# A graph network on one core: the message sum kept in its PSUM bank, four banks for it, and the gather buffer released at the add

### What does this kernel compute?

```python
edge_index = jnp.stack([src, dst])
x = _layernorm(x + _L0_gnn_ref(x, attn_l, attn_r, src, dst), axis=-1)
x = _layernorm(x + _L1_gnn_ref(x, edge_index, edge_attr_16, msg_w, msg_b, upd_w, upd_b), axis=-1)

def _L1_gnn_ref(x, edge_index, edge_attr, msg_w, msg_b, upd_w, upd_b):
    src = edge_index[0]
    dst = edge_index[1]
    for l in range(3):
        m_in = jnp.concatenate([x[dst], x[src], edge_attr], axis=1)
        m = jax.nn.relu(m_in @ msg_w[l] + msg_b[l])
        agg = jax.ops.segment_sum(m, dst, num_segments=n)
        u_in = jnp.concatenate([x, agg], axis=1)
        x = jax.nn.relu(u_in @ upd_w[l] + upd_b[l])
    return x
```

### Which lines change?

The add writes its sum into the PSUM bank instead of the rows, and all four passes that make the parts take it from there (the rest pass writes it back there too). So that a bank can be held that long, `pre_bank` has four banks (2, 3, 6, 7) in place of two, and PE waits for the low part of the same half one loop pass ago. POOL now waits for the add of the half that held its slot.

```diff
--- before.py
+++ after.py
@@ -208,7 +208,7 @@
             return ps[:, pair % 2, 0:256].bitcast(BF16)
 
         def pre_bank(half):
-            return ps[:, 2 + half % 2, :].rearrange("p (t d) -> p t d", d=D)
+            return ps[:, (2, 3, 6, 7)[half % 4], :].rearrange("p (t d) -> p t d", d=D)
 
         def agg_slot(tile):
             return ps[:, 4 + tile % 4 // 2, 256 * (tile % 2):256 * (tile % 2) + 256].rearrange(
@@ -504,7 +504,7 @@
                                 pool.wait_ge(s_idx[b], g * 16 + (16 * ITERS + 16))
                             if not first:
 
-                                pool.wait_ge(s_lo[2 * b + h], g)
+                                pool.wait_ge(s_add, held(pool, g * 4 + (2 * b + h - 3)))
                             if h == 0 or not first:
                                 hold_waits(pool, s_past[0])
                             gather(rows, q_table, b, h * H, h * H + H, s_rows[b][h])
@@ -653,13 +653,11 @@
             def edge(layer):
                 def part_hi(g4, q):
                     act.wait_ge(s_add, g4 + (q + 1))
-                    nc.scalar.activation(msg[:, q % 2, 0, :, :], rows[:, q // 2 % 2, q % 2 * H:q % 2 * H + H, :],
-                                         ACT.Relu).then_inc(s_hi, 1)
+                    nc.scalar.activation(msg[:, q % 2, 0, :, :], pre_bank(q), ACT.Relu).then_inc(s_hi, 1)
 
                 def part_mid(g4, q):
                     act.wait_ge(s_rest, g4 + (q + 1))
-                    nc.scalar.copy(msg[:, q % 2, 1, :, :], rows[:, q // 2 % 2, q % 2 * H:q % 2 * H + H, :]
-                                   ).then_inc(s_mid, 1)
+                    nc.scalar.copy(msg[:, q % 2, 1, :, :], pre_bank(q)).then_inc(s_mid, 1)
 
                 def halves(i, first):
                     g = held(act, layer * ITERS + i)
@@ -903,8 +901,8 @@
                                 sums(g, g32, q - 2, 2 * k, 2 * k + 2, start=first and q == 2)
                             if k == 0 and h == 0:
                                 pe.wait_ge(s_edge[b], g * 16 + 16)
-                            if k == 0 and (not first or q >= 2):
-                                pe.wait_ge(s_add, g4 + (q - 1))
+                            if k == 0 and not first:
+                                pe.wait_ge(s_lo[q], g)
                             pe.wait_ge(s_tc, g16 + (p + 1))
                             for tt in range(2):
                                 t = 2 * k + tt
@@ -1280,13 +1278,13 @@
                         v.tensor_tensor(a, a, agg_slot(tau)[:, :, 0:D], ALU.add).then_inc(s_acc, 1)
 
                 def rest(g4, q):
-                    m = rows[:, q // 2 % 2, q % 2 * H:q % 2 * H + H, :]
+                    m = pre_bank(q)
                     dve.wait_ge(s_hi, g4 + (q + 1))
                     v.scalar_tensor_tensor(m, m, 0.0, msg[:, q % 2, 0, :, :], ALU.max, ALU.subtract
                                            ).then_inc(s_rest, 1)
 
                 def low(g4, q):
-                    m = rows[:, q // 2 % 2, q % 2 * H:q % 2 * H + H, :]
+                    m = pre_bank(q)
                     dve.wait_ge(s_mid, g4 + (q + 1))
                     v.tensor_tensor(msg[:, q % 2, 2, :, :], m, msg[:, q % 2, 1, :, :], ALU.subtract
                                     ).then_inc(s_lo[q % 4], 1)
@@ -1313,8 +1311,8 @@
                             prepare(q + 1, nxt, t, t + 1)
                         dve.wait_ge(s_pre, g16 + 4 * (q + 1))
                         dve.wait_ge(s_rows[b][h], g * 128 + 128)
-                        m = rows[:, b, h * H:h * H + H, :]
-                        v.tensor_tensor(m, m, pre_bank(q), ALU.add).then_inc(s_add, 1)
+                        v.tensor_tensor(pre_bank(q), rows[:, b, h * H:h * H + H, :], pre_bank(q), ALU.add
+                                        ).then_inc(s_add, 1)
 
 
                 for u in range(GU):
```

### Where does the old version spend its time?

The page is one execution under the profiler, slowest core; times in us unless marked ns, Lnnn a source line. Parts: engine busy times, 40 slices in busy tenths (PEclk is TensorE's granted clock), DMA queues, the critical chain, the costliest instruction groups (busy, mean ns, idle before and its releaser), DMA issues.

```text
span 9264.2 us, 305137 instructions
## 1 busy us (share of the span) xinstructions
PE 6756.1 (73%) x103650; PEld 5661.0 (61%) x103650; DVE 6335.3 (68%) x24530; ACT 3147.4 (34%) x7253; POOL 6769.3 (73%) x6813
## 2 busy tenths in 40 slices
PE   3444444444488888888888888888878888888887
PEld 2343333333367776777657777777766776777775
DVE  7777777767766666666666666666666666666666
ACT  3334334433333333333333333333324333333333
POOL 6777777777367777777757777777776777777773
PEclk8666666666666666666776666666667667666667
DMA  3111111111111111111111111111111111111111
GB/s 66 40 39 40 40 39 39 39 40 39 39 38 36 35 36 36 35 35 36 35 36 36 35 36 36 35 35 36 35 32 41 35 36 35 35 35 36 36 35 46
DMA packets 423383, 349.00 MB, mean 38 GB/s; under 512 B 243053, under 2 KB 301325, under 8 KB 423055
## 3 DMA queue, kind: packets, MB, share of 16 engines
q0 software_dynamic: 212992, 220.23, 11.7%
q1 hardware_dynamic: 210319, 127.86, 5.2%
HBM read 307.59 MB, written 40.00 MB: 38 GB/s over the span
## 4 chain that ended last, share of the span: by engine, by line
POOL 66%; issue 25%; DVE 4%; PE 3%; DMA 2%; DVEq 1%; POOLq 0%; ACT 0%; SPq 0%; ACTq 0%
POOL rows_raw L456 66%; DMA rows_raw<-x_ext,idx 1%; PE ps L828 1%; PE ps L814 1%; DVE shared L1017 1%; PE ps L801 1%; DVEq L1354 1%; PE ps L731 1%; DMA idx<-in_src_cols 0%; DVE fwd L1064 0%; DVE x_t_raw L1069 0%; POOLq L322 0%; DVE p_raw L1008 0%; DVE shared L997 0%; POOLq L1349 0%
## 5 line engine op out<-in xcount | busy, mean ns | idle before, releaser
L456 POOL DMA_INDIRECT rows_raw<-q_table,idx x4992 | 4870.4, 976 | 1549.3 <-issue 1520.5
L1280 DVE TENSOR_TENSOR agg_raw<-agg_raw,ps 128x128 f32 x4992 | 1403.2, 281 | 1352.1 <-PE ps L876 794.2
L913 PE MATMUL ps<-w_e,edge_f 51*128 51x64 bf16 x14976 | 1550.2, 221 | 1019.1 <-ACT hot_t L678 1011.9
L917 PE MATMUL ps<-shared,hot_t 128*128 128x64 bf16 x29952 | 2245.9, 225 | 0.0
L456 POOL DMA_INDIRECT rows_raw<-x_ext,idx x1664 | 1812.4, 1089 | 582.2 <-issue 530.4
L876 PE MATMUL ps<-shared 128*128 128x64 bf16 x29952 | 1823.2, 226 | 21.5 <-DVE agg_raw L1280 20.4
L917 PEld LDWEIGHTS ps<-shared,hot_t 128*128 128x128 bf16 x29952 | 1527.2, 116 | 379.2
L913 PEld LDWEIGHTS ps<-w_e,edge_f 51*128 51x128 bf16 x14976 | 834.2, 107 | 1442.3 <-ACT hot_t L678 1098.7
L876 PEld LDWEIGHTS ps<-shared 128*128 128x128 bf16 x29952 | 1648.0, 123 | 24.4 <-DVE agg_raw L1280 24.1
L678 ACT COPY hot_t<-ps 128x512 bf16<-128x512 bf16 x2496 | 1376.6, 580 | 652.3 <-PE ps L892 645.4
L1269 DVE TENSOR_SCALAR shared<-iota,relc 128x256 bf16<-128x256 bf16 x5016 | 1470.9, 293 | 0.0
(11 more groups left out here) (164 smaller groups left out, 5260.2 us busy)
## 6 DMA issues: line engine op xcount, KB each, us to landing
rows_raw<-q_table,idx POOLq DMA_INDIRECT x4992
edge_f<-e_parts SPq DMA_DIRECT2D x312, 192.0 KB
rows_raw<-x_ext,idx POOLq DMA_INDIRECT x1664
e_parts<-x_t_raw SPq DMA_DIRECT2D x104, 192.0 KB, 2.1
x_t_raw<-in_edge_t SPq DMA_DIRECT2D x104, 128.0 KB
q_table<-shared SPq DMA_DIRECT2D x75, 128.0 KB, 2.0
idx<-in_src_cols SPq DMA_DIRECT2D x416, 8.0 KB
x_ext<-xs_t SPq DMA_DIRECT2D x2, 1617.0 KB, 21.0
```

The costliest lines, as they stand in the source:

```text
L456: nc.gpsimd.indirect_dma_start(dest[:, b, t, :], None, table, IndirectOffsetOnAxis(ap=idx[:, b, t:t + 1], axis=0)).then_inc(s, 16)
L913: nc.tensor.matmul(o, edge_f[0:KE, b, h * H + t, :], w_e3[0:KE, s, :], start=(s == 0), stop=False)
L917: last = nc.tensor.matmul(o, hot_t[:, p % 2, tt, j * PART:(j + 1) * PART], win[:, H * (q % 2) + t, j * PW + s * D:j * PW + (s + 1) * D], s ...
L1280: v.tensor_tensor(a, a, agg_slot(tau)[:, :, 0:D], ALU.add).then_inc(s_acc, 1)
```

### How long did it take before?

| | before |
|---|---|
| median of 3 runs | 9282.65 us (9276.76 to 9285.06) |
| profiled execution, span | 9264.2 us |
| POOL busy | 6769.3 us (73%) |
| PE busy | 6756.1 us (73%) |
| DVE busy | 6335.3 us (68%) |
| ACT busy | 3147.4 us (34%) |
| chain that ended last: POOL, issue | 66%, 25% |
| gathers of the message layers (4992) | 4870.4 us busy, 976 ns each |

### What was expected?

POOL's gather queue was taken to bound the edge stage. The earlier release and four banks were worth 0, and last passes exposed at layer ends under 2 us: 9282.65 + 0 + 1 = about 9284 us, range 9266 to 9308.

### Faster or slower?

The edit saved 1.2% of the run time.

The changed kernel took 9174.69 us (median of 4 runs, 9164.23 to 9181.27) against 9279.7 us (now the median of 4 runs): a ratio of 0.9884, 95% interval 0.9872 to 0.9895. It is 105 us faster, where no change was forecast, and it lies outside the range.

The account below looks back on a forecast made before the run.

Parts of the forecast that it names:

- POOL's gathers set the time of the edge stage: Edge stage: POOL's gathers are 74.2% of the chain of waits and their issue gaps 25.4%, with nothing of DVE, ACT or PE.
- A half of eight gathers so costs 8 x (0.976 + 0.305) = 10.25 us: POOL's gathers in the edge stage: 976 ns each plus 305 ns issue; 624 halves cost 6395 us.
- The earlier release: Gather buffer released at the add, not after the low part; POOL never stood in that wait, so worth 0.
- Four banks: PE gets four banks and waits for an older event; PE is fed by POOL's pace, so worth 0.
- POOL's register work: Computing the new wait's value on POOL, once a half; it should hide behind the running gather.
- The slower outcome that was named for it, 9315 us: POOL's register work doesn't hide and adds 32 us; slower by over 0.2% had chance 0.12.
- The passes' own times: Five passes a half move to PSUM; even 100 ns more on each of DVE's three is 0.3 us a half.
- leaves 3.3 us of every 10.25: DVE in the edge stage: busy 277.4 of 409.6 us, so 3.3 us of each 10.25 us half is free.

### Why was the prediction wrong?

The main cause. In the kernel before, DVE's rest pass and low pass each read two inputs from SBUF (the message sum in the gathered rows, and a bf16 part). A gather that POOL started while one of them ran, with 0.35 us or more of it left, took 1.38 to 1.48 us in place of 0.944; 260 of 4992 gathers did. POOL's gathers set the pace of the edge stage, so this was on the path. With the sum in PSUM each pass has one SBUF input, no gather takes 1.35 us, the mean falls from 976 to 950 ns, and the gathers' busy time by 130 us, 128 of them from gathers that started with 0.15 us or more of such a pass ahead. The kernel took 9174.7 us against 9279.7. With the whole change in place and only these two passes reading both inputs from SBUF again, it took 9278.4 us, gathers 977 ns. The Trainium skill's page "SBUF — State Buffer", section "Who interferes with whom", has the rule: a DVE instruction with two SBUF inputs contends with a GpSimd instruction that reads SBUF, as the second input comes through the shared read interface. By its section "Summary: rules for kernel authors", the one that is issued second is blocked until the first has finished. The traces agree for a gather that comes second: it ends some 0.8 us after the pass. They differ where the gather comes first: a pass that started less than 0.02 us before it or up to 0.04 us after it was longer by at most 0.06 us, not by the gather's 0.944, and a pass that started later added nothing to the gather and lost nothing. The section on interference also tells of a probe in which a tensor_tensor didn't stall a DMA that POOL issued; for the indirect gather here, which takes its row numbers from SBUF, the measurement decides: it was held up.

The second cause. With the gathers at 10.03 us a half (eight gathers and the passes on their rows), the loop of PE, ACT and DVE (PE fills a bank, DVE adds, ACT and DVE make the parts, PE sums them) becomes the second limit. When the old kernel had only DVE's two inputs moved to PSUM, the gathers were as fast (951 ns) but the time was 9216.5 us, 61 us gained: the loop fell 22 us behind, and POOL's idle time grew by 33 us. With ACT's two inputs moved as well it was 9166.6 us, the whole gain. The changed kernel with ACT's two inputs in SBUF took 9252.8 us, and with only DVE's two in SBUF nothing was gained. So gaining on POOL counts only as far as the loop follows. How ACT's reads help the loop is only in part shown. Its two passes take 597 and 586 ns from PSUM, 629 and 618 from SBUF, but its other copies got longer, and the net is some 23 ns a half. Wherever the loop ran behind the gathers, it mostly ran at one pace, 10.22 to 10.27 us a half, in the kernels with ACT reading SBUF and in those with ACT reading PSUM; the latter left it for a faster pace in 11 of 34 blocks of 12 halves (the whole change), the changed kernel with ACT reading SBUF in none of 41.

Point by point:

- POOL's gathers set the time of the edge stage: right for the kernel before, and the change acted through them.
- The step that failed: "A half of eight gathers so costs 8 x (0.976 + 0.305) = 10.25 us", taken as a cost that the change can't touch. The mean of 976 ns was a mix of a 944 ns gather and a slow class at 1.38 to 1.48 us; after the change it was 950, and a half cost 10.03 us. The slow class stood in the timeline before (a row of 1.39 us between rows of 0.94), beside a DVE pass with two SBUF inputs. Moving the passes' input was priced only by what it does to the passes.
- The earlier release is worth 0: right. With it undone the kernel took 9168.7 us.
- Four banks are worth 0: right. With two of them, 9158.1 us. But PE was not far from a limit of its own: in the middle of the edge stage it was busy for 84% of the time before and 88% after, and its lines lead the chain of waits after the change.
- POOL's register work hides: right. The gap before a gather stayed at 303 ns at the least and 305 in the median. The slower outcome that was named for it, 9315 us, had no part.
- The passes' own times: right within the bound (rest 683 to 711 ns, add 685 to 703, ACT's 32 ns shorter). But that DVE "leaves 3.3 us of every 10.25" was no slack of the loop. PE, ACT and DVE wait for one another in turn, and once POOL needed 10.03 us, moving ACT's two reads back to SBUF cost 78 us.

What stays open: why the loop settles at 10.22 to 10.27 us a half when it runs behind, and what lets it leave that pace. The clock granted to PE was 0.57 to 0.67 in the blocks of 12 halves at that pace and 0.61 to 0.77 in the faster ones, and no run here separates cause and effect. It is also open what the single gaps of 1.9 us before a gather are that POOL shows once it is held for a buffer, 23 of the 33 us of idle time when only DVE's inputs were moved. The two kernels that have DVE reading PSUM and ACT reading SBUF differ by 36 us (9216.5 the old one, 9252.8 the changed one); in the profiled executions the difference is in the third layer, where the old one left the common pace and the changed one didn't. Which of their other differences (the add and the rest pass writing PSUM, the banks, the release) makes it was not tried.

### What carries over to other kernels?

Where POOL's gathers set the pace, look at the distribution of their durations, not the mean, and lay the slow ones beside what DVE has in flight: a pass with two SBUF inputs that runs when a gather starts costs most of what is left of the pass (0.44 us where 0.57 us were left). Reading one of its inputs from PSUM takes that away, even if the pass gets no faster. Then ask whether the other engines' loop can follow the faster one; idle shares of single engines don't answer that. Here PE was idle for 16% and DVE for 32% of the edge stage before, and still the loop, once it ran behind, mostly took 10.22 to 10.27 us a half, no less than the 10.25 that the gathers had taken. The loop's own pace can be read only where it runs behind.

### What did the runs show of the hardware?

- A 128-row indirect gather takes 944 ns on POOL; started 0.02 us or more into a 680 ns DVE pass with two SBUF inputs, with at least 0.35 us of it left, it took 1.38 to 1.48 us (260 such meetings). Started less than 0.017 us into it, the gather took 0.94 us and the pass 0.72 to 0.74 (15 meetings). A pass with one SBUF and one PSUM input left it at 944 to 946 ns (means over 374 such meetings in the changed kernel and 372 in the old one with DVE's inputs moved), whether it wrote SBUF or PSUM.
- ACT's 128x512 f32 to bf16 passes read PSUM 32 ns faster than SBUF; ACT's copies of the one-hot matrix from PSUM took 590 ns in the kernels where those passes read PSUM, and 580 where they read SBUF. DVE's rest pass took 682 ns writing SBUF and 711 writing PSUM (mean of the middle layer; median 694 over all, up to 912 ns).
- A wait for a buffer that another engine frees can be named "issue" in the profile: in the old kernel with only DVE's inputs in PSUM and in the changed one with ACT's in SBUF, the held gathers at the starts of halves began 0.8 us after the end of the pass that freed their slot.
- The loop of PE, ACT and DVE, when behind the gathers, ran at 10.22 to 10.27 us a half in most blocks of 12 halves, whether ACT read SBUF or PSUM, at a granted clock of 0.57 to 0.67.
